# Stacked operands restacked by direct SBUF to SBUF transfers, one head at a time, and biases loaded as rows

**Profile.** One profiled execution on the slowest core, in us unless ns is written; L12 is line 12 of the kernel. 1 busy time (PEld: TensorE's weight loads), 2 busy tenths in 40 slices (PEclk: granted clock), 3 DMA queues, 4 the chain that ended last, 5 costly groups with the idle time before them and its releaser, 6 DMA issues. The chain is left out here.

```text
span 243.2 us, 3278 instructions; the slowest of 8 cores (236.0 to 243.2 us)
## 1 busy us (share of the span) xinstructions
PE 213.9 (88%) x1166; PEld 150.2 (62%) x1166; DVE 117.3 (48%) x206; ACT 109.8 (45%) x192; POOL 136.3 (56%) x124
## 2 busy tenths in 40 slices
PE   0588189988969999779999899999999999999994
PEld 0345153444435544338696688888888888888883
DVE  3887094768733883254349427413431342134314
ACT  5778076657635878611446233432333333243100
POOL 4227075849646699900264956676556756665320
PEclk9999769999995999999999999999999999999999
DMA  6459645998470000718999000000000000000004
GB/s 153 117 187 224 203 38 193 203 323 294 111 152 0 3 0 0 228 37 259 280 332 320 22 0 0 3 0 0 0 0 3 0 0 0 3 0 0 0 0 172
DMA packets 20063, 23.47 MB, mean 96 GB/s; under 512 B 5632, under 2 KB 11776, under 8 KB 20048
## 3 DMA queue, kind: packets, MB, share of 16 engines
q1 hardware_dynamic: 20048, 23.27, 33.8%
HBM read 18.40 MB, written 4.19 MB: 93 GB/s over the span
## 5 line engine op out<-in xcount | busy, mean ns | idle before, releaser
L649 DVE TENSOR_REDUCE negmax<-ps_s 128x1 fp32r<-128x512 f32 x64 | 42.4, 686 | 25.6 <-PE ps_s L806 25.1
L806 PE MATMUL ps_s<-arena 96*128 96x512 f32 x64 | 34.6, 547 | 19.6 <-DMA arena<-scratch 9.1
L467 POOL TENSOR_TENSOR arena<-probs,arena 128x512 fp32r<-128x512 f32 x30 | 38.8, 1293 | 17.2 <-ACT arena L569 17.2
L540 ACT ACTIVATE probs<-ps_t 128x512 f32<-128x512 f32 x64 | 36.5, 595 | 24.3 <-PE ps_t L827 23.8
L569 ACT ACTIVATE arena<-probs 128x512 fp32r<-128x512 f32 x30 | 19.0, 632 | 55.6 <-PE ps_s L766 21.8
L806 PEld LDWEIGHTS ps_s<-arena 96*128 96x128 f32 x64 | 14.6, 230 | 37.8 <-DVE negmax L649 12.0
L449 POOL TENSOR_TENSOR sdn_raw<-probs 128x512 f32<-128x512 f32 x16 | 20.6, 1287 | 26.1 <-ACT probs L540 21.6
L472 POOL TENSOR_TENSOR arena<-hv,arena 128x512 fp32r<-128x512 f32 x16 | 21.2, 1324 | 24.4 <-DVE arena L751 24.4
L827 PE MATMUL ps_t<-arena 97*128 97x512 f32 x64 | 29.3, 464 | 2.2 <-ACT arena L532 1.2
L764 PE MATMUL ps_t<-xt,arena 128*128 128x512 f32 (+1 forms) x64 | 23.6, 368 | 0.5 <-ACT hv L588 0.5
L764 PE MATMUL ps_s<-xt,arena 128*128 128x512 f32 (+1 forms) x64 | 23.4, 365 | 0.1
(11 more groups left out here) (151 smaller groups left out, 387.8 us busy)
## 6 DMA issues: line engine op xcount, KB each, us to landing
arena<-scratch SPq DMA_DIRECT2D x18, 256.0 KB, 5.5
scratch<-arena SPq DMA_DIRECT2D x12, 256.0 KB, 2.4
probs<-in_L_ffn_Wgate SPq DMA_DIRECT2D x5, 512.0 KB, 10.1
probs<-in_L_ffn_Wup SPq DMA_DIRECT2D x5, 512.0 KB, 11.0
probs<-in_L_ffn_Wdown SPq DMA_DIRECT2D x5, 512.0 KB, 10.3
xa<-in_x SPq DMA_DIRECT2D x4, 256.0 KB, 6.8
ct<-in_ctx SPq DMA_DIRECT2D x4, 256.0 KB, 7.3
sup_raw<-in_L_ffn_Ws_up SPq DMA_DIRECT2D x1, 1024.0 KB, 10.2
```

What stands on the lines that cost most here:

```text
L467: gp.tensor_tensor(shaped(w_slot(u)[:, 1, :], src), src, shaped(w_slot(u)[:, 0, :], src).bitcast(F32), ALU.subtract).then_inc(wlo_rdy, 1)
L540: nc.scalar.activation(probs[:, g % 2, h % HG, c, :], ps_t[c % 2][:], ACT.Exp).then_inc(t_free, 1)
L649: v.tensor_reduce(negmax[:, h % 2, c:c + 1], ps_s[c % 2][:], axis=AX.X, op=ALU.max, negate=True)\
L806: mm(ps_s[c % 2][:], qst[g % 2][0:STACK, j, c * P:(c + 1) * P], kst[g % 2][0:STACK, j, :], start=True, stop=True).then_inc(s_full, 1)
```

**Timings so far.**

- median of 3 runs: 244.35 us (241.65 to 244.68)
- profiled execution: 245.03 us, span of its slowest core 243.2 us
- spans of the 8 cores: 236.0 to 243.2 us
- TensorE busy: 213.9 us (88%)
- VectorE, ScalarE, GpSimd busy: 117.3, 109.8, 136.3 us
- moved by DMA: 23.47 MB; HBM read 18.40 MB, written 4.19 MB

**Computes.**

```python
x = x + tanh(g_xattn) * xattn(layernorm(x), ctx, ctx)   # x, ctx: (16, 256, 512) f32
x = x + tanh(g_ffn) * ffn(layernorm(x), ...)
# xattn: rows of the sequence are the heads' features (8 heads of 32 rows, per batch entry)
qk = einsum('bdm,bdn->bmn', qh, kh) / sqrt(32)          # contraction over 32
ret = einsum('bmn,bcn->bcm', softmax(qk), vh)           # 512 x 512 per head
# ffn: 8 experts; 6 routed (top 6 of 8 logits), 2 shared, hidden 256 each
g = einsum('td,ndh->tnh', xf, Wgate) + bgate
u = einsum('td,ndh->tnh', xf, Wup) + bup
routed_out = einsum('tnd,tn->td', einsum('tnh,nhd->tnd', silu(g) * u, Wdown) + bdown, w)
share = silu(xf @ Ws_up + bs_up) @ Ws_down + bs_down
```

**Change tried.** For groups 1 to 3 the scratch is gone. For each head six transfers of 32 rows by 512 words go from prep straight to kst and qst, and TensorE waits for each head by itself. The rows of groups 2 and 3 are issued behind the 24 transfers of group 1. The biases are loaded as 28 rows of 128 words and transposed by TensorE in a new piece "biasT" in slot 40; VectorE copies them out of PSUM. Where ScalarE waited for the stores to the scratch before it overwrote prep, it now waits for all transfers of that group's four heads.

```diff
@@ -39,6 +39,7 @@
 NEV = NSC + NRC
 HALF = TOK // 2
 EPS = 1e-5
+NBIAS = 2 * NRC + NSC
 STACK = 3 * HR
 AUG = STACK + 1
 
@@ -59,7 +60,7 @@
 VALS = 2
 STAT1, PREP1 = 2, 3
 STACKS = (0, 2, 7, 8)
-SMALL, ZERO, DERIVE = 32, 68, 73
+SMALL, BIAS, ZERO, DERIVE = 32, 40, 68, 73
 SPLITS = (49, 54, 55, 57, 61, 65)
 UP_FILL = (78, 79, 80, 85)
 
@@ -97,7 +98,7 @@
     slots[0][:0] = [("stat1", 0), ("prep", 0), ("stack", 0), ("init",), ("stat1", 1)]
     for j in range(1, HG):
         slots[STACKS[j]].insert(0, ("stack", j))
-    for at, kind in ((SMALL, "small"), (ZERO, "zero"), (DERIVE, "derive")):
+    for at, kind in ((SMALL, "small"), (BIAS, "biasT"), (ZERO, "zero"), (DERIVE, "derive")):
         slots[at].append((kind,))
     for u, n in enumerate(SPLITS):
         slots[n].append(("split", u))
@@ -127,7 +128,7 @@
     return seq
 
 
-MISC = ("shift", "vals", "denT", "denB", "norm2", "route1", "route2", "route3")
+MISC = ("biasT", "shift", "vals", "denT", "denB", "norm2", "route1", "route2", "route3")
 
 
 class Order:
@@ -155,8 +156,6 @@
     c_rows = ctx_in.rearrange("b s d -> (b s) d")
     o_rows = out.rearrange("b s d -> (b s) d")
 
-    scratch = nc.dram_tensor("scratch", [G, 4, P, D], F32, kind="Internal").ap()
-
     order = Order()
     seq, misc, up_at, unit_of = order.seq, order.misc, order.up, order.unit
 
@@ -214,8 +213,10 @@
         st6, spare = sb("st6", [P, 6]), sb("spare", [P, 1])
         mv1, ve1, rs1 = sb("mv1", [P, 2]), sb("ve1", [P, 1]), sb("rs1", [P, 1])
         mv2, ve2, rs2 = sb("mv2", [P, 2]), sb("ve2", [P, 1]), sb("rs2", [P, 1])
-        bias_g, bias_u, bias_s = sb("bias_g", [P, NRC]), sb("bias_u", [P, NRC]), sb("bias_s", [P, NSC])
-        bg_h, bs_h = sb("bg_h", [P, NRC]), sb("bs_h", [P, NSC])
+        bias_rows = sb("bias_rows", [NBIAS, P])
+        bias, bias_half = sb("bias", [P, NBIAS]), sb("bias_half", [P, NBIAS])
+        bias_g, bias_u = bias[:, 0:NRC], bias[:, NRC:2 * NRC]
+        bg_h, bs_h = bias_half[:, 0:NRC], bias_half[:, 2 * NRC:NBIAS]
         brt = sb("brt", [NE, 1])
         gates, tg = sb("gates", [P, 2]), sb("tg", [P, 2])
         wrt_raw, wrt = sb("wrt_raw", [P, NC, NE]), sb("wrt", [P, 2, NC, NE], F32R)
@@ -250,8 +251,7 @@
             sem(n) for n in ("ln1_mv", "ln1_rs", "qn_rdy", "qh_rdy", "q_rdy", "kh_rdy", "k0_rdy", "k_rdy"))
         stk0 = [sem(f"stk0_{j}") for j in range(HG)]
         stk_dma = [sem(f"stk_dma{j}") for j in range(HG)]
-        scr = [sem(f"scr{g}") for g in range(G)]
-        stk = [sem(f"stk{g}") for g in range(G)]
+        stk = [sem(f"stk{h}") for h in range(NH)]
         s_full, nm_rdy = sem("s_full"), sem("nm_rdy")
         t_full, t_free, pre_done = sem("t_full"), sem("t_free"), sem("pre_done")
         m_full, m_free = sem("m_full"), [sem("m_free0"), sem("m_free1")]
@@ -339,43 +339,44 @@
                     sp.wait_ge(qh_rdy, 1)
                     sp.dma_start(qst[0][2 * HR:STACK, j, :].bitcast(F32), prep[0][rows, QH, :].bitcast(F32))\
                         .then_inc(stk_dma[j], 16)
-            for g in range(1, G):
-
-                for w in (KH, KL, QH, QL):
-                    if w == KH:
-                        sp.wait_ge(k_rdy, g)
-                    elif w == QH:
-                        sp.wait_ge(q_rdy, g)
-                    sp.dma_start(scratch[g, w], prep[g % 2][:, w, :].bitcast(F32)).then_inc(scr[g], 16)
-                sp.wait_ge(scr[g], 64)
+            def restack(g, j):
+
+                h, src = HG * g + j, prep[g % 2]
+                rows = slice(HR * j, HR * j + HR)
+                if j == 0:
+                    sp.wait_ge(k_rdy, g)
                 if g >= 2:
-
-                    sp.wait_ge(t_full, (g - 1) * HG * NC)
-                for q, (k_src, q_src) in enumerate(blocks):
-                    to = slice(HR * q, HR * q + HR)
-                    sp.dma_start(kst[g % 2][to].bitcast(F32),
-                                 scratch[g, k_src].rearrange("(j r) d -> r j d", j=HG)).then_inc(stk[g], 16)
-                    sp.dma_start(qst[g % 2][to].bitcast(F32),
-                                 scratch[g, q_src].rearrange("(j r) d -> r j d", j=HG)).then_inc(stk[g], 16)
-                if g == 1:
-                    for later in range(2, G):
-                        load_rows(later)
-                    for j, src in enumerate((g_xattn, g_ffn)):
-                        sp.dma_start(gates[:, j:j + 1], src.rearrange("(a b) -> a b", a=1).to_broadcast((P, 1)))\
-                            .then_inc(ld_small, 16)
-                    for dst, src in ((bias_g, bgate), (bias_u, bup)):
-                        sp.dma_start(dst[:], src.rearrange("n (c p) -> p (n c)", p=P),
-                                     allow_slow_non_contiguous=True).then_inc(ld_small, 16)
-                    sp.dma_start(bias_s[:], bs_up.rearrange("(c p) -> p c", p=P),
-                                 allow_slow_non_contiguous=True).then_inc(ld_small, 16)
-                    sp.dma_start(bd_raw[0:NR, :], bdown).then_inc(ld_small, 16)
-                    for r in (NR, NR + 1):
-                        sp.dma_start(bd_raw[r:r + 1, :], bs_down.rearrange("(a n) -> a n", a=1)).then_inc(ld_small, 16)
-                    sp.dma_start(brt[:], bg.rearrange("(e a) -> e a", a=1)).then_inc(ld_small, 16)
-                    sp.dma_start(wrt_raw[:], Wg.rearrange("(k p) e -> p k e", p=P)).then_inc(ld_small, 16)
-                elif g == 2:
-                    sp.dma_start(sup_raw[:], Ws_up.rearrange("(k p) h -> p k h", p=P)).then_inc(ld_sup, 16)
-                    load_expert(0)
+                    sp.wait_ge(t_full, (h - 2 * HG + 1) * NC)
+                for q, (k_src, _) in enumerate(blocks):
+                    sp.dma_start(kst[g % 2][HR * q:HR * q + HR, j, :].bitcast(F32), src[rows, k_src, :].bitcast(F32))\
+                        .then_inc(stk[h], 16)
+                if j == 0:
+                    sp.wait_ge(q_rdy, g)
+                for q, (_, q_src) in enumerate(blocks):
+                    sp.dma_start(qst[g % 2][HR * q:HR * q + HR, j, :].bitcast(F32), src[rows, q_src, :].bitcast(F32))\
+                        .then_inc(stk[h], 16)
+
+            for j in range(HG):
+                restack(1, j)
+            for later in range(2, G):
+                load_rows(later)
+            for j, src in enumerate((g_xattn, g_ffn)):
+                sp.dma_start(gates[:, j:j + 1], src.rearrange("(a b) -> a b", a=1).to_broadcast((P, 1)))\
+                    .then_inc(ld_small, 16)
+            sp.dma_start(bias_rows[0:NRC, :], bgate.rearrange("n (c p) -> (n c) p", p=P)).then_inc(ld_small, 16)
+            sp.dma_start(bias_rows[NRC:2 * NRC, :], bup.rearrange("n (c p) -> (n c) p", p=P)).then_inc(ld_small, 16)
+            sp.dma_start(bias_rows[2 * NRC:NBIAS, :], bs_up.rearrange("(c p) -> c p", p=P)).then_inc(ld_small, 16)
+            sp.dma_start(bd_raw[0:NR, :], bdown).then_inc(ld_small, 16)
+            for r in (NR, NR + 1):
+                sp.dma_start(bd_raw[r:r + 1, :], bs_down.rearrange("(a n) -> a n", a=1)).then_inc(ld_small, 16)
+            sp.dma_start(brt[:], bg.rearrange("(e a) -> e a", a=1)).then_inc(ld_small, 16)
+            sp.dma_start(wrt_raw[:], Wg.rearrange("(k p) e -> p k e", p=P)).then_inc(ld_small, 16)
+            for j in range(HG):
+                restack(2, j)
+            sp.dma_start(sup_raw[:], Ws_up.rearrange("(k p) h -> p k h", p=P)).then_inc(ld_sup, 16)
+            load_expert(0)
+            for j in range(HG):
+                restack(3, j)
 
             per_parity = HG * NC * D
             for e in range(1, NR):
@@ -485,7 +486,8 @@
                         for j in range(HG):
                             act.wait_ge(stk_dma[j], 16 * N_DMA[j])
                     elif g == 3:
-                        act.wait_ge(scr[1], 64)
+                        for j in range(HG):
+                            act.wait_ge(stk[HG + j], 96)
                     nc.scalar.activation(prep[g % 2][:, KH, :], ct[:, g, :], ACT.Copy).then_inc(kh_rdy, 1)
                     if g == 0:
                         for q in range(2):
@@ -511,8 +513,6 @@
                             .then_inc(zeros, 1)
                 elif kind == "prep":
                     g = piece[1]
-                    if g == 3:
-                        act.wait_ge(scr[1], 64)
                     act.wait_ge(qn_rdy, g + 1)
                     nc.scalar.activation(prep[g % 2][:, QH, :], normed(g)[:], ACT.Copy).then_inc(qh_rdy, 1)
                 elif kind == "small":
@@ -563,7 +563,8 @@
                     if u >= len(W_RING):
                         act.wait_ge(*used(u - len(W_RING)))
                     elif W_RING[u] >= PREP[1]:
-                        act.wait_ge(scr[G - 1], 64)
+                        for j in range(HG):
+                            act.wait_ge(stk[HG * (G - 1) + j], 96)
                     else:
                         act.wait_ge(t_full, (G - 1) * HG * NC)
```

(15 more changed lines are left out.)

**Estimate beforehand.** Issuing one transfer every 0.63 us was taken to limit the gain: 244.35 - 1 - 1.1 - 1 + 0.2 = 241.5 us. With the faster case weighed in it said 241.0 us, between 233 and 246.

**Effect.** The kernel needs nearly the same time, 0.38% less.

The changed kernel takes 242.65 us against 243.27 us before (medians of 20 runs each). The ratio is 0.9962, with a 95% interval of 0.9943 to 0.998: about 0.9 us faster, clear of noise, and far less than the 9.1 us of waits that stood in the profile. The ratio leaves out a few executions in a slower state that the chip shows with either kernel (one of the changed kernel took 259.5 us), so it is not exactly that of the medians. Over the eight cores the profiled spans are 238.1 to 241.0 us (mean 239.4), and were 236.0 to 243.2 us (mean 239.8).

The account below looks back on a forecast made before the run.

Parts of the forecast that it names:

- the new stop: In group 1, TensorE stops until about 31 us because group 2's rows are issued behind the 24 transfers.
- 1 us won at group 1: Ahead of group 1, the 5.75 us wait ends, but a stop for group 2's rows leaves 1 us won.
- 1.1 at group 2: Ahead of group 2, TensorE's wait of 1.14 us for restacked operands should go in full.
- 1 at group 3: At group 3, about 1 us won of the 2.22 us wait and low clock; ScalarE's first weight split waits.
- less 0.2: The added transpose of the biases on TensorE costs 0.2 us.
- the waits for stacks: In attention, TensorE's three waits for restacked operands ahead of groups 1, 2 and 3: 9.1 us together.
- the 5.75: TensorE's wait in us for restacked operands ahead of group 1 in the kernel before.
- the low clock: After the stop in group 1, TensorE runs at the low clock again; no separate size given.
- the bias loads' 7 us: On the issuing queue, the change takes away about 7 us of slow bias loads, bias_u alone 5.04 us.
- The other side named in the forecast: Issues closer than 0.63 us: all 9.1 us and some 5 us of half clock go; over 2% faster, chance 0.38.

**Why the prediction was off.**

The forecast had the sign and the mechanism of the new stop, and was wrong in size. It added 1 us won at group 1, 1.1 at group 2 and 1 at group 3, less 0.2, to 241.5 us, and said 241.0 us for the chance of a larger gain: some 3 us won. Measured were 0.9 us. It also started 1.1 us too high, from the median of three runs, 244.35 us; over 20 runs the kernel before takes 243.27 us.

The main cause of the small gain: the change takes away the wait for the trip through DRAM, but fills the one queue with 72 small transfers, each of which holds it for 0.62 us, from 12 to 74 us. The rows of group 2 therefore go out at 28.0 us instead of 19.9, VectorE gets them at 30.9 us (mean of the cores; 30.7 before), and TensorE stands 5.2 to 6.3 us for them on every core (mean 5.7), where it stood 2.8 to 5.8 us (mean 4.2) for the stacks of group 1. With two transfers per head instead of six and the same bytes, the kernel took 236.63 us, 2.5% under the kernel before, and TensorE had neither this stop nor one at group 3; with that in group 1 alone, 238.03 us. With six transfers per head and only the rows issued ahead of them it took 243.46 us, no gain: the stop moved to group 3. (The kernels with two transfers per head copy the high parts alone; their scores are wrong, and they serve to measure the queue.)

Point by point:

- That the waits for stacks would end: right. None is left in the profile after.
- That group 2's rows would be issued near 28 us and land near 31: right, at 28.04 and 31.02 us on the slowest core.
- That TensorE would stand until about 31 us, and 1 us of the 5.75 would still be won: this step failed. The mean of the cores is 1.2 us behind at the end of group 0. On the slowest core VectorE took the rows up 0.7 us earlier than before, much as the forecast has it (31.02 against 31.73 us), and group 0 still ended 1.5 us later (42.35 against 40.86 us). The stop does not end when the rows land: TensorE resumed at 32.93 us, 1.9 us after VectorE had them (1.9 us on the mean of the cores too), when the statistics and the reduction behind them were done. Before, VectorE did this work while TensorE had products to do.
- In the same step the forecast named the low clock but did not price it. TensorE resumed at the lower of its two levels, 1.2 GHz, and stayed there until 41.3 us, 8.4 us long; before, it resumed at 29.32 us and was back at 2.4 GHz by 34.3 us, 5.0 us later. Between 22 and 46 us the granted clock was 0.79 on every core after, and 0.72 to 1.00, mean 0.83, before. How much of the loss is the clock and how much the 1.9 us is not measured.
- The 5.75 us of that step came from one core, the slowest of one execution. The other seven waited 2.8 to 5.1 us, and their VectorE took the rows up at 30.5 us on average, not at 31.73, so on the mean there was nothing to win.
- That group 2's wait of 1.14 us would go: right in kind, too small. It was 1.1 to 3.6 us on five cores, and 1.8 us were won there on average.
- That group 3 would give 1 us: wrong in size, again from one core. The other seven cores had no such wait over 0.7 us before. After, the first weight split waits until 75.6 us on the slowest core and stops TensorE by 0.9 to 2.0 us on four cores, as foreseen in kind; the mean lost 0.2 us.
- That the bias loads' 7 us were no gain of their own: right for the metric. The bias part alone measured a ratio of 0.9997, since behind those loads the queue waits for group 2's parts to be made; the mean core gained about 1 us by it.
- The other side named in the forecast, issues that come closer together than 0.63 us, so that the kernel ends near 230 us, did not happen. Its size was about twice too large: with a third of the issues neither stop was there, and the kernel came to 236.6 us, 6.5 us under the one before.

The Trainium skill, in its front page "Trainium Kernel Development and Optimization", under Key Constraints, says that transfers issued from several engines share the same DMA engines, and that using more than one issuing engine "only saves the sequencer's issue time". That was the resource short in group 1; no run here issues from a second engine, so how much that would give was not tried.

**What to carry to other kernels.**

When a transfer through memory is replaced by many direct ones, count the issues on the queue as well as the latency: number times issue time (here 72 x 0.62 = 45 us in a stretch of 62 us) is time that the queue cannot give to anything else, and the first victim is whatever stands next in it, not the transfer itself. Moving a load ahead in a full queue moved the wait to the next reader here (243.46 us); fewer issues paid (236.63 us). Whether another place for the large loads would pay too was not tried. Let a stop end when the waiting engine can go on, not when the data land: between the two lay 1.9 us. And take a wait that is to be won from all cores, not from the slowest one of one execution.

**What the runs showed of the hardware.**

- An SBUF to SBUF transfer on this queue mostly took 0.57 to 0.62 us to issue with 32 rows (64 KB) and with 96 rows (192 KB) alike. Right behind 2.5 MB of weights it took longer: 4.17 us for three of 64 KB, 1.72 us for one of 192 KB. So did the last of eight of 192 KB in a row in two groups of three (1.72 and 1.66 us). Loads of 128 rows (256 KB) from DRAM took 0.43 to 0.58 us in the changed kernel.
- The Trainium skill, page "DMA: Bandwidth & Descriptors", section Bandwidth, from measurements of loads from HBM, advises batching transfers to 1 MiB or more and calls those under 64 KB dominated by descriptors. The runs agree that few large ones win, but for another reason: the median landing of the 64 KB transfers was 2.0 us and of the 192 KB ones 3.2 us, and it was the issuing that was full.
- Of two bias loads of 6 KB in 4-byte pieces, one after the other, the first held the queue for 0.65 us and the second for 5.04 us; as rows of 512 bytes they took 0.40 and 0.36 us.
- Two transfers of 192 KB issued behind 2.5 MB of loads at 53.5 to 56.8 us were waited for until 68.4 us. The eight of that group took 8.5 to 10.8 us to land, by core, where eight with no large load ahead took 3.0 to 3.2 us.
